# Rounding the high parts of h by transfers, and half of one quad's squares on TensorE

## What was changed

The high parts of quads 1 to 3 are made by transfers on the GpSimd queue that cast h into fp32r (before: quads 1 and 3 by ScalarE, quad 2 by VectorE). Tiles 2 and 3 of quad 2 are squared on TensorE, and the fourth power of quad 2 and its adding transfer cover two tiles instead of four. Chunk 5 goes the way of `scale` and `widen` instead of `scale_direct`. The second half of the output rows is scaled and stored in two pieces. The order of work changes on ScalarE, VectorE and TensorE.

```diff
@@ -59,10 +59,14 @@
 NQ = 4
 QUAD = 2048
 
-DIRECT = {0: 1, 4: 2, 5: 2, 6: 2, 8: 2, 9: 3, 10: 1, 11: 2, 12: 2}
+DIRECT = {0: 1, 4: 2, 6: 2, 8: 2, 9: 3, 10: 1, 11: 2, 12: 2}
 FC_CHUNKS = 9
 
-HIGH_BY_VECTOR = (2,)
+
+FOURTH_TILES = {0: 4, 1: 4, 2: 2}
+
+
+HIGH_BY_TRANSFER = (1, 2, 3)
 
 
 def width(c):
@@ -88,6 +92,7 @@
     N_SUBJ = 8
     assert MT == 2 and T == 512 and B == 4
 
+    OUTPUTS = [(0, slice(0, T)), (1, slice(0, T // 2)), (1, slice(T // 2, T))]
     S_BATCH, S_SIDE, S_COND = MT, MT + B, MT + B + C
     x_tiles = x.rearrange("(m p) t -> p m t", p=P)
 
@@ -190,7 +195,7 @@
         relu_done = sem("relu_done")
         h_ready = sem("h_ready")
         h_hi_ready = sem("h_hi_ready")
-        h_hi_copied = sem("h_hi_copied")
+        h_rounded = [sem(f"h_rounded{q}") for q in range(NQ)]
         h_lo_ready = sem("h_lo_ready")
         acc_full = sem("acc_full")
         gram_mm = sem("gram_mm")
@@ -231,7 +236,7 @@
 
         def highs_by_scalar(q):
 
-            return len([p for p in range(q + 1) if p not in HIGH_BY_VECTOR])
+            return len([p for p in range(q + 1) if p not in HIGH_BY_TRANSFER])
 
         def wait_final(eng, c):
             if not all_direct(c):
@@ -266,10 +271,10 @@
             sp.dma_start(small_sb[:, :], small).then_inc(small_in, 16)
             for m in range(MT):
                 sp.dma_start(x_sb[:, m, :], x_tiles[:, m, :]).then_inc(x_in[m], 16)
-            for m in range(MT):
-                sp.wait_ge(rows_ready, m + 1)
-                sp.dma_start(out[m * P:(m + 1) * P, :], x_sb[:, m, :]).then_inc(stored, 16)
-            sp.wait_ge(stored, 16 * MT)
+            for k, (m, cols) in enumerate(OUTPUTS):
+                sp.wait_ge(rows_ready, k + 1)
+                sp.dma_start(out[m * P:(m + 1) * P, cols], x_sb[:, m, cols]).then_inc(stored, 16)
+            sp.wait_ge(stored, 16 * len(OUTPUTS))
 
         @block.gpsimd
         def _(pool):
@@ -284,11 +289,22 @@
                 load(c)
             nc.gpsimd.memset(minus_half[:, :], -0.5).then_inc(pool_consts, 1)
             nc.gpsimd.memset(ones_sq[:, :], 1.0).then_inc(pool_consts, 1)
-            pool.wait_ge(fourth_ready, 2)
-            pool.dma_start(h[:, 0, :, :], h[:, 1, :, :], accum_op=ALU.add).then_inc(added, 16)
-            pool.wait_ge(fourth_ready, 3)
-            pool.wait_ge(added, 16)
-            pool.dma_start(h[:, 0, :, :], h[:, 2, :, :], accum_op=ALU.add).then_inc(added, 16)
+
+            def round_high(q):
+                pool.wait_ge(h_ready, q + 1)
+                pool.dma_start(h_hi[:, q, :, :], h[:, q, :, :]).then_inc(h_rounded[q], 16)
+
+            def add_fourths(q, n):
+                pool.wait_ge(fourth_ready, q + 1)
+                if q > 1:
+                    pool.wait_ge(added, 16 * (q - 1))
+                pool.dma_start(h[:, 0, 0:n, :], h[:, q, 0:n, :], accum_op=ALU.add).then_inc(added, 16)
+
+            round_high(1)
+            round_high(2)
+            add_fourths(1, 4)
+            round_high(3)
+            add_fourths(2, 2)
             pool.wait_ge(pool_consts, 4)
             pool.wait_ge(ms_step, 3)
             nc.gpsimd.tensor_tensor(rinv[:, :], ms_eps[:, :], minus_half[:, :], ALU.pow).then_inc(rinv_ready, 1)
@@ -337,7 +353,8 @@
             def fourth(q):
 
                 act.wait_ge(h_lo_ready, q + 1)
-                nc.scalar.activation(h[:, q, :, :], h[:, q, :, :], ACT.Square).then_inc(fourth_ready, 1)
+                n = FOURTH_TILES[q]
+                nc.scalar.activation(h[:, q, 0:n, :], h[:, q, 0:n, :], ACT.Square).then_inc(fourth_ready, 1)
 
             def high(q):
                 act.wait_ge(relu_done, q + 1)
@@ -363,11 +380,11 @@
                     rows = slice(b * C, (b + 1) * C)
                     nc.scalar.copy(cond_w[rows, m, b * C:(b + 1) * C],
                                    cond_sel[rows, m, :]).then_inc(cond_ready, 1)
+            y_high(0)
             digit(0)
+            y_low(0)
+            y_high(1)
             digit(1)
-            y_high(0)
-            y_high(1)
-            y_low(0)
             y_low(1)
             digit(2)
             widen(1)
@@ -377,17 +394,17 @@
             widen(3)
             digit(5)
             relu(0)
-            square(0)
             digit(6)
             high(0)
+            widen(5)
             digit(7)
+            square(0)
             digit(8)
             relu(1)
             widen(7)
+            fourth(0)
             square(1)
-            high(1)
             digit(9)
-            fourth(0)
             relu(2)
             widen(9)
             square(2)
@@ -398,7 +415,6 @@
             widen(10)
             digit(11)
             fourth(2)
-            high(3)
             widen(11)
             digit(12)
             widen(12)
@@ -450,14 +466,10 @@
                     nc.vector.tensor_tensor(fold_sb[:, 0, :], fold_sb[:, 0, :], fold_sb[:, 1, :], ALU.add
                                             ).then_inc(folded, 1)
 
-            def high(q):
-                dve.wait_ge(h_ready, q + 1)
-                nc.vector.tensor_copy(h_hi[:, q, :, :], h[:, q, :, :]).then_inc(h_hi_copied, 1)
-
             def low(q):
                 dve.wait_ge(h_ready, q + 1)
-                if q in HIGH_BY_VECTOR:
-                    dve.wait_ge(h_hi_copied, HIGH_BY_VECTOR.index(q) + 1)
+                if q in HIGH_BY_TRANSFER:
+                    dve.wait_ge(h_rounded[q], 16)
                 else:
                     dve.wait_ge(h_hi_ready, highs_by_scalar(q))
                 nc.vector.tensor_tensor(h_lo[:, q, :, :], h[:, q, :, :], h_hi[:, q, :, :].bitcast(F32),
@@ -510,10 +522,10 @@
             difference(1)
             absolute(2)
             scale_direct(0)
-            scale(1)
             level(2)
             absolute(3)
             difference(2)
+            scale(1)
             level(3)
             absolute(4)
             difference(3)
@@ -525,37 +537,36 @@
             level(5)
             absolute(6)
             difference(5)
-            scale_direct(4)
+            absolute(7)
             level(6)
-            absolute(7)
             difference(6)
             absolute(8)
             level(7)
-            scale_direct(5)
+            scale_direct(4)
+            scale(5)
             difference(7)
             level(8)
+            absolute(9)
             difference(8)
-            absolute(9)
+            scale_direct(6)
             scale(7)
-            scale_direct(6)
+            low(0)
             level(9)
             absolute(10)
             difference(9)
-            low(0)
             scale_direct(8)
+            absolute(11)
             level(10)
             scale(9)
-            absolute(11)
             difference(10)
             scale_direct(9)
             low(1)
+            absolute(12)
             level(11)
-            absolute(12)
             scale(10)
             difference(11)
-            high(2)
+            scale_direct(10)
             low(2)
-            scale_direct(10)
             level(12)
             scale(11)
             difference(12)
@@ -580,10 +591,11 @@
             dve.wait_ge(rinv_ready, 1)
             for m in range(MT):
                 dve.wait_ge(x_in[m], 16)
-            for m in range(MT):
+            for m, cols in OUTPUTS:
                 dve.wait_ge(acc_full, m + 1)
-                nc.vector.scalar_tensor_tensor(out=x_sb[:, m, :], in0=acc_ps[:, m, :], scalar=rinv[:, m:m + 1],
-                                               in1=x_sb[:, m, :], op0=ALU.mult, op1=ALU.add).then_inc(rows_ready, 1)
+                nc.vector.scalar_tensor_tensor(out=x_sb[:, m, cols], in0=acc_ps[:, m, cols], scalar=rinv[:, m:m + 1],
+                                               in1=x_sb[:, m, cols], op0=ALU.mult, op1=ALU.add
+                                               ).then_inc(rows_ready, 1)
 
         @block.tensor
         def _(pe):
@@ -711,7 +723,7 @@
             idle(1)
             y_remainder(0)
             y_remainder(1)
-            idle(2)
+            idle(1)
             means(3)
             first_product(0, 0)
             means(4)
@@ -719,37 +731,39 @@
             idle(1)
             means(5)
             first_product(2, 0)
+            means(6)
             first_product(2, 1)
-            means(6)
+            means(7)
             first_product(3, 0)
-            means(7)
+            means(8)
             first_product(3, 1)
-            means(8)
             first_product(4, 0)
             first_product(4, 1)
             first_product(5, 0)
+            first_product(5, 1)
             means(9)
-            first_product(5, 1)
             first_product(6, 0)
             first_product(6, 1)
-            means(10)
             first_product(7, 0)
             first_product(7, 1)
+            means(10)
             first_product(8, 0)
+            first_product(8, 1)
             means(11)
-            first_product(8, 1)
             projection(9, 0)
```

(8 more changed lines are left out.)

## What the kernel has to compute

```python
# x: (32, 64, 512); per core 4 batches, so 256 rows of 512
w = weights[subjects]; b = bias[subjects]
y = einsum('bct,bcd->bdt', x, w) + b[:, :, None]
w1 = ternary(W_fc)            # 2048 x 512, groups of 64: scale = mean|w|, q = clip(round(w/scale), -1, 1)
h  = square(relu(einsum('bsd,hd->bsh', y, w1)))
hn = h * rsqrt(mean(square(h), -1) + eps)
w2 = ternary(W_proj)          # 512 x 2048
out = x + einsum('bsh,dh->bsd', hn, w2)
```

## The kernel as it stood

| | |
|---|---|
| time, median of 3 runs | 60.48 us (59.9 to 61.19) |
| the profiled execution's own time | 60.01 us |
| its span on the slowest core | 58.2 us (all cores 57.4 to 58.2) |
| TensorE matmuls busy | 51.5 us (88%) |
| VectorE busy | 48.7 us (84%) |
| ScalarE busy | 42.0 us (72%) |
| GpSimd busy | 10.4 us (18%) |
| transfers on the GpSimd queue | 56.6% of 16 engines' span |

### One profiled run, no edit

One profiled execution on the slowest core, in us unless ns is written; L12 is line 12 of the kernel. 1 busy time (PEld: TensorE's weight loads), 2 busy tenths in 40 slices (PEclk: granted clock), 3 DMA queues, 4 the chain that ended last, 5 costly groups with the idle time before them and its releaser, 6 DMA issues.

```text
span 58.2 us, 879 instructions; the slowest of 8 cores (57.4 to 58.2 us)
## 1 busy us (share of the span) xinstructions
PE 51.5 (88%) x303; PEld 39.2 (67%) x306; DVE 48.7 (84%) x86; ACT 42.0 (72%) x51; POOL 10.4 (18%) x24
## 2 busy tenths in 40 slices
PE   1999978994999999999999979999999999999700
PEld 0333656362977989997988959685878788588400
DVE  4379865685999999999999999999999998991730
ACT  4718422875899999999999999999999993500000
POOL 2999992000000000000000000006001400004000
PEclk9999999999999999999999999999999999999995
DMA  0799999999999999999995000000790295000054
GB/s 0 184 248 145 139 152 152 128 175 156 158 180 152 166 173 166 177 177 169 172 186 107 3 11 0 0 0 6 152 208 0 45 208 107 0 0 0 0 204 156
DMA packets 2884, 6.64 MB, mean 114 GB/s; under 512 B 320, under 2 KB 576, under 8 KB 2880
## 3 DMA queue, kind: packets, MB, share of 16 engines
q0 software_dynamic: 2160, 5.24, 56.6%
q1 hardware_dynamic: 720, 1.35, 8.4%
HBM read 9.21 MB, written 0.52 MB: 167 GB/s over the span
## 4 chain that ended last, share of the span: by engine, by line
ACT 40%; DMA 25%; issue 14%; PE 8%; DVE 4%; POOL 4%; POOLq 0%; ACTq 0%
DMA w_raw<-w_all 17%; ACT w_tern L302 16%; DMA h<-h 8%; ACT z_relu L316 6%; PE acc_ps L663 6%; ACT h L323 5%; ACT wt L309 5%; ACT h L340 4%; POOL w_raw L277 3%; ACT h_hi L344 3%; DVE x_sb L585 1%; PE gram_ps L632 1%; DVE fold_sb L446 1%; DVE w_diff L425 1%; DVE fold_sb L450 1%
## 5 line engine op out<-in xcount | busy, mean ns | idle before, releaser
L302 ACT ACTIVATE w_tern<-w_diff 128x1024 int16<-128x1024 bf16 (+2 forms) x13 | 16.1, 1248 | 3.5 <-DVE w_diff L425 3.5
L612 PE MATMUL z_ps<-y_hi,wt 128*128 128x256 f32 x64 | 16.8, 299 | 0.1
L612 PE MATMUL z_ps<-y_lo,wt 128*128 128x256 f32 x64 | 15.6, 282 | 0.0
L612 PEld LDWEIGHTS z_ps<-y_hi,wt 128*128 128x128 f32 x64 | 12.2, 190 | 1.1 <-ACT wt L309 0.7
L612 PEld LDWEIGHTS z_ps<-y_lo,wt 128*128 128x128 f32 x64 | 12.2, 191 | 0.1
L425 DVE TENSOR_TENSOR w_diff<-w_raw,w_level 128x1024 int16<-128x1024 int16 (+2 forms) x13 | 10.5, 809 | 0.1
L596 PE MATMUL mean_ps<-w_abs,block_mean 128*128 128x256 bf16 (+2 forms) x50 | 8.7, 296 | 2.0 <-DVE w_abs L412 1.8
L439 DVE TENSOR_TENSOR wt<-w_tern,w_level 128x1024 fp32r<-128x1024 int16 (+2 forms) x9 | 10.4, 1160 | 0.0
L649 PE MATMUL acc_ps<-wt,h_hi 128*128 128x512 f32 x24 | 9.7, 405 | 0.0
L649 PE MATMUL acc_ps<-wt,h_lo 128*128 128x512 f32 x24 | 9.4, 392 | 0.0
L309 ACT CAST wt<-w_tern 128x1024 fp32r<-128x1024 bf16 (+2 forms) x8 | 7.9, 984 | 0.9 <-DVE w_tern L432 0.9
(11 more groups left out here) (60 smaller groups left out, 56.5 us busy)
## 6 DMA issues: line engine op xcount, KB each, us to landing
w_raw<-w_all POOLq DMA_DIRECT2D x4, 512.0 KB, 21.7
w_raw<-w_all POOLq DMA_DIRECT2D x7, 256.0 KB, 11.7
h<-h POOLq DMA_DIRECT2D x2, 512.0 KB, 4.5
x_sb<-x SPq DMA_DIRECT2D x2, 256.0 KB, 5.4
out<-x_sb SPq DMA_DIRECT2D x2, 256.0 KB, 2.1
small_sb<-small SPq DMA_DIRECT2D x1, 291.0 KB, 3.0
w_raw<-w_all POOLq DMA_DIRECT2D x2, 128.0 KB, 6.6
```

What stands on the lines that cost most here:

```text
L302: nc.scalar.activation(part(w_tern, c).bitcast(I16), part(w_diff, c).bitcast(BF16), ACT.Tanh, scale=DIGIT_SCALE).then_inc(digit_ready, 1)
L612: mm = nc.tensor.matmul(z_ps[:, q % 2, j * ROWS:(j + 1) * ROWS], fc_stationary(q, j, t), y[:, t, :], start=(t == 0 and y is y_hi), stop=(t ...
```

## Forecast, written ahead of the run

TensorE was taken to bound the kernel from 17 us to the last projection's end; +1.05 - 0.3 - 0.3 + 0.25 = +0.7 us on 60.48 gave 61.2 us; predicted 61.1 us, range 59.7 to 62.4 us.

## On the chip

Run time went up by 0.85%.

The changed kernel took 60.35 us (median of 21 executions, 60.13 to 65.2), the kernel before, run beside it, 59.93 us (21 executions). The ratio is 1.0085, with a 95% interval of 1.0059 to 1.0112: 0.5 us slower on 59.93 (the two medians are 0.42 us apart), and clear of noise. (Ratios here compare undisturbed executions alone.) The profiled execution has a span of 58.7 us on its slowest core, core 7, and 58.0 to 58.7 us over all cores, against 57.4 to 58.2 us before; the granted clock was 0.991 to 1.000.

A forecast was written before the change was run, and what follows sets the result against it.

The forecast's parts named there:

- What bounds the kernel: From 17 us to the end of the last projection: TensorE bounds, with VectorE and ScalarE, also full, feeding it just in time.
- The start: VectorE's start: scale(1), moved behind difference(2), makes widen(2), which the third product waits for, come later; +0.25 us.
- The idle matmul dropped on TensorE: TensorE's start: the dropped idle matmul lies before a wait for weights, so leaving it out changes nothing; 0 us.
- The squares: TensorE, two quarters of quad 2's squares: eight new matmuls, with switches into squares staying at two; +1.05 us.
- The closed waits: Waits of the fourths for the folded sums and for chunk 11's absolute values should go; -0.3 us each.
- The transfers not waited for: Transfers that round h have over 4.5 us ahead of each low part, so they add no time; 0 us.
- the three stores: Output end: three stores instead of two start the last bytes later but move fewer; 0 us.

## Afterwards

### Why the total came out near the forecast and three of its steps did not

The main cause of the measured outcome, 0.5 us slower, is the new order of ScalarE's first work. For each half of the rows ScalarE casts the high part of y (y_high), TensorE subtracts it, and ScalarE casts the rest (y_low). The cast y_high(1) now stands behind y_low(0), which waits for TensorE, so that TensorE waits 1.25 us for y_high(1) ahead of all products. The new start alone, put into the kernel before, made it 1.23% slower (ratio 1.0123, 1.0045 to 1.0201); the changed kernel with only that pair swapped back was 0.49% faster than the kernel before (ratio 0.9951, 0.9912 to 0.9990) instead of 0.85% slower. The rest of the change is a gain that this start outweighs.

- **What bounds the kernel.** The forecast said TensorE, fed just in time, from 17 us to the end of the last projection. For the changed kernel it held: from the third product on (the first that needs the digits of chunk 2) it takes 36.34 or 36.35 us to the end of the last projection on every core. A later start also shifted the end by nearly as much: with the new start alone the third product came 0.83 us later and the kernel was 0.74 us slower. For the kernel before it held less well: the chain that ended last ran for 40% over ScalarE and for 8% over TensorE, and its stretch of 36.80 us still had 0.9 us of waits to close. The Trainium skill says in "Perfetto Trace Analysis", section Identifying the Most-Contended Engine, that busy time of matmuls is no good measure of how near TensorE is to its limit, since they are pipelined. The trace agrees: the kernel before showed TensorE busy for 6.00 of 6.00 us in one stretch and 5.00 of 5.00 us in another, and the idle time listed between matmuls from the third product on came to 0.4 us on core 7, less than half of what was won.
- **The start, forecast at +0.25 us.** This step failed. It was put on scale(1), VectorE's scaling of the digits of chunk 1, moved out of an idle time of VectorE; with ScalarE's old start in both, moving scale(1) back did not change the time (ratio 0.9954 either way). What was not looked at was ScalarE's order. From the span's start to the third product the changed kernel took 0.95 us more, and swapping y_high(1) and y_low(0) back took the 0.95 us away; counted from the second y product, all of the new order cost 1.2 us and this pair 0.79. The idle matmul dropped on TensorE, forecast at 0 because it stood ahead of a wait for weights, gave back 0.2 us. That wait was on core 2 alone, the core whose rows the forecast used; on the other seven the fourth means, and VectorE with them, waited for the idle matmuls. The Trainium skill says in "PSUM — Partial Sum Buffer", section Engine vs sequencer instructions, that the queues of ScalarE, VectorE and GpSimd are strictly first in, first out. The trace agrees: y_high(1) had its input and a free engine at 12.7 us and began at 13.86 us.
- **The squares, forecast at +1.05 us.** Over-sized by more than twice: without them the stretch from the third product to the end of the last projection shrank by 0.42 us. Two reasons. The 1.05 us was the listed time of eight overlapping matmuls; from their first start to the start of the next projection it is 0.81 us (37.67 to 38.48 us in the changed kernel, and 44.81 to 45.62 us for eight of them in the kernel before). And they stand where TensorE would have waited 0.37 us for scale_direct(9), VectorE's scaling of the weights of the next projection.
- **The closed waits, forecast at -0.3 and -0.3 us.** These were the waits for the folded sums and for the absolute values of chunk 11. Both went as said (each 0.3 to 0.4 us by distances from start to start), but they were not all, so that this term was sized too small. The stretch fell by 0.46 us although the squares cost 0.42 us, so 0.88 us of waits closed. Besides the two named there were short ones before, for scale_direct(9), for the widening of chunk 10 and for the absolute values of chunk 7, of 0.1 to 0.3 us each; none was counted. The transfers hold 0.29 us of the 0.88: with the high parts made by ScalarE and VectorE again the stretch was 36.63 us. The rest is with the orders, the half fourth power and chunk 5 together, which no run took apart.
- **The transfers not waited for, and the three stores, forecast at 0.** Both held within 0.05 us. The final scaling ended 0.91 us after the last projection instead of 0.79, and the stores behind it made up for most: from the last projection to the end it is 3.32 us against 3.26 in the median of the cores.
- **The sum.** The terms gave +0.7 us (the number put down, 61.1 us on 60.48, is +0.6), measured was +0.5 us, 60.35 us on 59.93. The near hit is luck, two errors against each other: the start 0.7 us too cheap, the stretch behind it 0.9 us too dear (+0.45 forecast, -0.46 measured).

### What to carry to other kernels

Where two engines hand work back and forth at a start (cast, remainder, cast), go through each engine's order item by item and ask what each item waits for: one that waits for another engine must not stand ahead of one that is ready and that the same engine waits for next. Cost an added matmul by the distance from start to start and by what TensorE would do in its place, not by its listed duration. And when a change has several parts, weigh each part's stretch by itself; here a gain of 0.46 us and a loss of 0.95 us gave a total that looked like one small loss. Read a wait on more than one core before pricing a term by it: the wait for weights that two terms of the start went by was on one core of eight, and it moved from run to run. A start that is won back can also run into it, as the weights come at their own time: in the three runs with the earlier start two to four of the eight cores waited for a chunk of weights after 15 us, in the changed kernel and the other three with its start none.

### What the runs showed of the hardware

- TensorE can be listed as busy without a break and still hold waits of 0.1 to 0.3 us: the listed ends of matmuls overlap the next by 0.16 us (256 and 512 columns of f32) to 0.36 us (the means of 512 columns), and a wait shorter than that leaves no idle time in the row. Distances from start to start (0.12 us for 256 columns, 0.23 us for 512 columns of f32) show it: on core 7 of the kernel before the first projection of chunk 10 came 1.06 us after the start of eight squares instead of 0.81, and its row lists no idle time.
- A transfer that rounds 512 KB of h from SBUF to SBUF took 2.9 to 5.0 us from issue to landing (three of them on core 7 of the changed kernel), and its issue on GpSimd 0.54 to 0.56 us, against 0.90 us for an accumulating one of the same size.
